# A change of order around two expert routers and one attention head, with twelve added matmuls

## What was changed

In short: the split of the down weights on ScalarE goes from slots 25 to 28 to slots 19 to 22. For tiles 0 and 1, the first expert product of a slot stands between the two scores on TensorE, and its activation between the two exponentials on ScalarE. Odds and shared activations of router 0 stand between the exponentials of slot 23; its ranks are computed after the second maximum of slot 24. Router 1 is computed in one piece in slot 41, and the shared expert's activations follow in slot 42. Two vector instructions are merged into one in two places. Three matmuls of no use (388 columns, into bank 5) are added in each of slots 23 to 26. In step 1 of the second attention the reciprocals of head 0 and the low part of the values go behind the turning of head 1.

```diff
KEYS_LATE_AT = [9, 10, 11, 12]
 QUERIES_LATE_AT = 13
-DOWN_SPLIT_AT = SHARED_AT[0] + 3
-HEADS_SPLIT_AT = [DOWN_SPLIT_AT + N_GROUPS, DOWN_SPLIT_AT + N_GROUPS + 1, SHARED_AT[1] + 2, SHARED_AT[1] + 3]
+DOWN_SPLIT_AT = SHARED_AT[0] - 3
+HEADS_SPLIT_AT = [SHARED_AT[0] + 3 + N_GROUPS, SHARED_AT[0] + 4 + N_GROUPS, SHARED_AT[1] + 2, SHARED_AT[1] + 3]
...
     chain.step(dve.tensor_tensor(r["ge"][:], other, mine, ALU.is_ge))
     chain.done()
-    for t in range(n):
-        chain.step(dve.tensor_tensor(r["ge"][:, t, :, :], r["ge"][:, t, :, :], before[:], ALU.mult))
+    chain.step(dve.tensor_tensor(r["ge"][:], r["ge"][:], before[:].unsqueeze(1).to_broadcast([P, n, E, E]), ALU.mult))
     chain.done()
...
-def normalized(dve, chain, r, dst, v):
+def normalized(dve, chain, r, dst, v, times=1.0):
     chain.step(dve.tensor_reduce(r["sum"][:], v, AX.X, ALU.add))
...
     chain.step(dve.reciprocal(r["rsum"][:], r["sum"][:]))
     chain.done()
-    return dve.tensor_tensor(dst, v, over_experts(r["rsum"][:], r["tiles"]), ALU.mult)
+    return dve.scalar_tensor_tensor(out=dst, in0=v, scalar=times, in1=over_experts(r["rsum"][:], r["tiles"]),
+                                    op0=ALU.mult, op1=ALU.mult)
...
         act.activation(kT[rows, g, 2 * P * p:2 * P * (p + 1)], a_ps_kT[p][rows, :], ACT.Copy).then_inc(kT_ready, 1)
-    def a_scalar_unit(act, n):
+    def a_scalar_unit(act, n, between):
         u, h = unit_of(n)
         for k in range(2):
+            if k == 1:
+                between()
             if a_real(n):
...
         act.activation(b_hT[0][:, k.start:k.stop, :], b_ps_t[g % 2][:, 0:len(k), :], ACT.Copy).then_inc(hT_hi, 1)
+    def b_first_silu(act, n):
+        for t, e in experts_in(n)[:1]:
+            if t < 2:
+                b_silu(act, t, e)
+
     def b_scalar_steps(act, n):
-        for t, e in steps_in(n):
-            if e < E:
+        for m, (t, e) in enumerate(experts_in(n)):
+            if t >= 2 or m > 0:
                 b_silu(act, t, e)
...
             b_high_hT(act, NT - 1, g)
+    def b_shared_silus(act, u):
+        for t in range(2 * u, 2 * u + 2):
+            b_silu(act, t, E)
+
     def ab_scalar(act):
+        def between_exps(n):
+            if n == SHARED_AT[0] + 1:
+                b_odds(act, 0)
+                b_shared_silus(act, 0)
+            b_first_silu(act, n)
+
         for n in range(N_SLOTS):
...
                 if n == VALUES_AT[u] + 1:
                     a_scalar_zT(act, u)
-            a_scalar_unit(act, n)
+            a_scalar_unit(act, n, lambda: between_exps(n))
             if n in KEYS_LATE_AT:
...
                 if n == SHARED_AT[u] - 1:
                     b_high_xT(act, u)
-                if n == SHARED_AT[u] + 1:
-                    b_odds(act, u)
-                    for t in range(2 * u, 2 * u + 2):
-                        b_silu(act, t, E)
+            if n == SHARED_AT[1]:
+                b_odds(act, 1)
             b_scalar_steps(act, n)
+            if n == SHARED_AT[1] + 1:
+                b_shared_silus(act, 1)
             if DOWN_SPLIT_AT <= n < DOWN_SPLIT_AT + N_GROUPS:
...
             chain.done()
             chain.step(dve.reciprocal(r["p"][:], r["e"][:]))
+            chain.done()
+
+        def shared():
             for k in range(2):
                 b_hidden(dve, chain, 2 * u + k, E)
-            chain.done()
+
+        def ranks():
+            expert_ranks(dve, chain, r, before)
...
             chain.step(of_top_k(dve, r, r["e"][:], r["p"][:]))
             chain.done()
-            chain.step(normalized(dve, chain, r, r["w"][:], r["e"][:]))
+            chain.step(normalized(dve, chain, r, r["w"][:], r["e"][:], 0.5 if u == 0 else 1.0))
             chain.done()
-            if u == 0:
-                chain.step(dve.tensor_scalar(r["w"][:], r["w"][:], 0.5, None, ALU.mult))
-                chain.done()
-
-        return [logits, odds, lambda: expert_ranks(dve, chain, r, before), weights]
+
+        return {"logits": logits, "odds": odds, "shared": shared, "ranks": ranks, "weights": weights}
...
                 if n == SHARED_AT[u]:
                     b_low_xT(dve, u)
-                if n == SHARED_AT[u] + 1:
-                    router[u][0]()
-                if n == SHARED_AT[u] + 2:
-                    router[u][2]()
+            if n == SHARED_AT[0] + 1:
+                router[0]["logits"]()
+            if n == SHARED_AT[0] + 2:
+                router[0]["shared"]()
...
                 if n == VALUES_AT[u]:
                     a_vector_z(dve, chain, u)
-                if n == SHARED_AT[u] + 1:
-                    router[u][1]()
+            if n == SHARED_AT[0] + 1:
+                router[0]["odds"]()
             if n == VALUES_AT[0] + 2:
...
             if n == SHARED_AT[1]:
                 c_consts(dve, chain)
-            for u in range(HALVES):
-                if n == SHARED_AT[u] + 2:
-                    router[u][3]()
+                router[1]["logits"]()
+                router[1]["odds"]()
+            if n == SHARED_AT[0] + 2:
+                router[0]["ranks"]()
+                router[0]["weights"]()
             b_vector_steps(dve, chain, n, pieces)
+            if n == SHARED_AT[1]:
+                router[1]["ranks"]()
+                router[1]["weights"]()
+            if n == SHARED_AT[1] + 1:
+                router[1]["shared"]()
         for g in range(N_GROUPS):
...
             b_down(pe, *DOWN_SLOTS[n - 1])
+    def beside_scores(n):
+
+        return [(t, e) for t, e in experts_in(n)[:1] if t < 2]
+
     def ab_tensor(pe):
...
             else:
                 a_scores(pe, n, (1,))
+                for t, e in beside_scores(n):
+                    b_gate_up(pe, t, e)
                 a_scores(pe, n + 1, (0,))
...
                 if n == SHARED_AT[u] - 1:
                     b_turn_x(pe, u)
+            if SHARED_AT[0] < n <= SHARED_AT[0] + 4:
+                a_keep_clock(pe, 3, kT[:, 0, 0:QKV0], 5)
             if VALUES_AT[0] < n < SHARED_AT[0]:
...
             if n == QUERIES_LATE_AT:
                 a_turn_late_queries(pe)
-            for t, e in steps_in(n):
+            for t, e in steps_in(n)[len(beside_scores(n)):]:
                 b_gate_up(pe, t, e)
...
             if s >= 1:
                 cross_part(s, 0)
-            invert(s - 1, 0)
-            invert(s - 1, 1)
+            if s != 1:
+                invert(s - 1, 0)
+                invert(s - 1, 1)
             low_pT(s - 2, 0)
             low_z(s - 3)
-            if s >= 1:
+            if s >= 2:
                 low_v(s)
...
             if s in (1, 2):
                 rotate_rest(s)
+            if s == 1:
+                invert(0, 0)
+                invert(0, 1)
+                low_v(1)
             if s == H1:
                 normalize_last(0)
                 normalize_last(1)
```

## The computation

```python
x = x + attn0(layernorm(x))      # 16 heads of 16, 4 key groups, float16, causal
x = x + ffn0(layernorm(x))       # below
x = x + attn1(layernorm(x))      # 16 heads of 128, rotary, causal, float32
x = x + ffn1(layernorm(x))       # 8 experts, top 2, exact gelu

def ffn0(x):
    shared = silu(x @ Wg_s) * (x @ Wu_s) @ Wd_s
    probs = sigmoid(x @ Wr + br + rb)             # 8 experts
    top_v, top_i = top_k(probs, 2)
    w = one_hot_sum(top_i, top_v / sum(top_v))
    return shared + sum(w[..., e:e+1] * (silu(x @ Wg[e]) * (x @ Wu[e]) @ Wd[e]) for e in range(8))
```

## Where the time went without the edit

| what | value |
|---|---|
| time of the kernel, median of 3 (lowest, highest) | 364.83 us (362.5, 388.95) |
| time of the profiled execution | 363.35 us |
| its span on the slowest core (all cores) | 361.6 us (357.5 to 361.6) |
| mean granted TensorE clock of the cores, share of full | 0.972 to 0.994 |
| TensorE matmuls busy, slowest core | 329.3 us (91%) |
| VectorE busy | 280.2 us (77%) |
| ScalarE busy | 241.0 us (67%) |
| GpSimd busy | 166.7 us (46%) |
| TensorE's share of the chain of work that ended last | 64% |
| VectorE's share of that chain | 19% |

### Its profile

The page is one execution under the profiler, slowest core; times in us unless marked ns, Lnnn a source line. Parts: engine busy times, 40 slices in busy tenths (PEclk is TensorE's granted clock), DMA queues, the critical chain, the costliest instruction groups (busy, mean ns, idle before and its releaser), DMA issues.

```text
span 361.6 us, 6781 instructions; the slowest of 8 cores (357.5 to 361.6 us)
## 1 busy us (share of the span) xinstructions
PE 329.3 (91%) x2191; PEld 270.8 (75%) x2191; DVE 280.2 (77%) x770; ACT 241.0 (67%) x537; POOL 166.7 (46%) x146
## 2 busy tenths in 40 slices
PE   7978775887998999988999999999999999898995
PEld 2456454766888999966888988888988888785885
DVE  5989978567557746889878888988888988746886
ACT  2778643773225324767988888888888778876842
POOL 5289750562005100166467655457655429223544
PEclk9899989699699999999999999999999999999999
DMA  4599933243500000065452212344422122000001
GB/s 108 179 331 194 251 82 86 62 78 70 204 0 3 1 2 0 18 188 175 151 173 58 59 40 66 80 110 116 112 49 56 43 47 61 0 2 0 1 3 58
DMA packets 27430, 29.97 MB, mean 83 GB/s; under 512 B 17954, under 2 KB 19204, under 8 KB 27268
## 3 DMA queue, kind: packets, MB, share of 16 engines
q1 hardware_dynamic: 27396, 29.55, 30.8%
HBM read 17.48 MB, written 0.52 MB: 50 GB/s over the span
## 4 chain that ended last, share of the span: by engine, by line
PE 64%; DVE 19%; ACT 8%; issue 5%; DMA 2%; SPq 0%; DVEq 0%; ACTq 0%
PE bank L1778 11%; PE bank L1862 9%; PE bank L1893 8%; PE bank L1913 6%; PE bank L1297 6%; PE bank L1828 6%; PE bank L1880 5%; PE bank L1325 4%; DVE a_nmax L809 3%; PE bank L2279 2%; ACT a_probs L720 2%; DVE b_hid L1130 2%; PE bank L1312 1%; DVE c_cross L1656 1%; PE bank L2254 1%
## 5 line engine op out<-in xcount | busy, mean ns | idle before, releaser
L1520 POOL TENSOR_TENSOR c_turn<-c_raw,cosT 128x512 f32<-128x512 f32 (+1 forms) x32 | 44.9, 1406 | 90.3 <-ACT c_raw L1550 86.4
L1478 POOL TENSOR_TENSOR c_w_lo<-c_w_raw,c_high 128x512 fp32r<-128x512 f32 x32 | 49.5, 1553 | 31.2 <-ACT c_high L1472 31.2
L1893 PE MATMUL bank<-c_pT,c_v 128*128 128x512 f32 (+2 forms) x192 | 46.4, 354 | 0.0
L1778 PE MATMUL bank<-c_xT,c_high 128*128 128x512 f32 (+2 forms) x160 | 44.3, 365 | 0.4 <-issue 0.4
L1862 PE MATMUL bank<-c_qkT 128*128 128x128 f32 (+3 forms) x128 | 40.4, 437 | 4.5 <-issue 2.2
L720 ACT ACTIVATE a_probs<-bank,a_nmax 128x128 f16<-128x128 f32 (+1 forms) x64 | 31.6, 526 | 18.4 <-DVE a_nmax L809 17.9
L265 DVE CUSTOM_DVE_ANT_0 bank<-bank,causal 128x128 f32<-128x128 f32 (+1 forms) x64 | 30.9, 503 | 12.2 <-PE bank L1862 12.2
L1567 ACT ACTIVATE c_probs<-bank,c_nmax 128x128 f32<-128x128 f32 (+1 forms) x64 | 33.8, 528 | 6.8 <-DVE c_nmax L265 5.4
L1297 PE MATMUL bank<-b_gu_hi,b_xT 128*128 128x352 f32 x128 | 36.3, 343 | 1.7 <-DVE b_hid L1130 1.7
L1674 DVE TENSOR_TENSOR c_qkT<-c_turn,c_cross 128x512 f32<-128x512 f32 (+1 forms) x32 | 34.2, 1068 | 0.6
L1702 DVE TENSOR_TENSOR c_pT<-bank,c_pT 128x512 fp32r<-128x512 f32 (+1 forms) x64 | 30.8, 481 | 4.1 <-ACT c_pT L1581 4.1
(11 more groups left out here) (288 smaller groups left out, 869.6 us busy)
## 6 DMA issues: line engine op xcount, KB each, us to landing
c_cross<-c_raw SPq DMA_DIRECT2D x60, 128.0 KB, 2.3
c_w_raw<-in_c SPq DMA_DIRECT2D x2, 2048.0 KB, 17.9
c_w_raw<-in_c SPq DMA_DIRECT2D x4, 1024.0 KB, 5.1
b_gu_raw<-in_b SPq DMA_DIRECT2D x2, 1408.0 KB, 16.7
b_dn_raw<-in_b SPq DMA_DIRECT2D x1, 1664.0 KB, 21.1
d_up_raw<-in_d SPq DMA_DIRECT2D x4, 256.0 KB, 3.4
d_dn_raw<-in_d SPq DMA_DIRECT2D x4, 256.0 KB, 3.3
xres<-x SPq DMA_DIRECT2D x4, 128.0 KB, 3.4
```

Of the source, the lines that this page charges most:

```text
L1478: pool.tensor_tensor(head_low(h)[:, cols], head_raw(h)[:, cols], head_high(h)[:, cols].bitcast(F32), ALU.subtract).then_inc(w_lo, 1)
L1520: pool.tensor_tensor(turn[:, j, cols], raw[:, h % 2, j, cols], cosT[:, cols], ALU.mult).then_inc(qk_cos[j], 1)
L1778: last = pe.matmul(dst[:, tokens], head_part(a, h, at + c * HD1, HD1), c_xT[m][:, c, tokens], start=(k == 0), stop=(k == 3 * NC - 1))
L1893: last = pe.matmul(c_ps_z[:, j * P:S], v[a][:, (h // 2) % 2, j, (h % 2) * HD1:(h % 2 + 1) * HD1], c_pT[m][:, T_AT[j]:T_AT[j + 1]], start=( ...
```

## A guess before measuring

From about 54 to 88 us, the loop of scores, maxima and exponentials with VectorE's waits was taken to set the pace. Gains 1.2 + 3 + 0.5 + 0.7 + 0.8 + 0.5 = 6.7 us from some 364 gave 358.5 us, range 353.5 to 364.0.

## On the chip

The edit cost 0.63% of the run time.

The changed kernel takes 365.93 us (median of 15 runs, lowest 364.56) where the kernel before takes 363.64 us (15 runs beside them, lowest 361.90). The ratio is 1.0063 with a 95% interval of 1.0048 to 1.0077: slower by about 2.3 us. The profiled execution has a span of 364.6 us on its slowest core, core 7 (360.8 to 364.6 us); before it was 361.6 us on core 4.

What follows compares the result with a forecast made beforehand.

Steps and rivals of the forecast that it cites:

- the four splits leave a crowded stretch, I count 0.5 us net: Slots 19 to 22: the down weights' four ScalarE splits of 1.06 us leave this crowded stretch, gaining 0.5 us net.
- the extra matmuls fill idle time, half of 1.5 us, 0.7 us: TensorE, 66 to 70 us: added matmuls fill idle time; a held clock makes 4.00 us 2.5; half counted, 0.7 us.
- the expert product and its activation moved forward: Expert slots: product ahead of the next scores brings its activation early, 0.3 us off waits in ten slots, 3 us.
- Router 0 gains what was forecast: First router: odds and shared activations between exponentials remove VectorE's 0.86 us wait; with merged instructions about 1.2 us.
- The second router: Second router: earlier weights remove TensorE's 0.84 us hold-up by the first weighted expert, counted as 0.8 us.
- Head 1's turning: Second attention: 0.67 us of VectorE work and two reciprocals leave from ahead of awaited maxima, 0.5 us gain.
- The rival named: Expert slots: ScalarE splits and expert product delay exponentials some 0.3 us in 14 slots, clock still drops, 369 us; chance unstated.

## Looking back

### Why the prediction was wrong

The forecast was 358.5 us and a faster kernel; the changed kernel took 365.93 us, 0.63% more than the kernel before (interval 0.48 to 0.77%).

**The main cause** is two costs of some 3 us each, which outweigh what the new order wins: the early split of the down weights put work of GpSimd beside the first router on VectorE, and the twelve added matmuls moved TensorE's fetches of instructions onto transfers that are waited for, which is 1.9 us of what they cost. With the split of the down weights put back in slots 25 to 28 the kernel took 363.01 us, with the twelve matmuls of no use taken out 362.78 us, and with both 359.43 us, a ratio to before of 0.9906 (0.9878 to 0.9934). That is 0.9 us above the forecast, in part by luck: the loop in it won 1.5 us more than forecast, and two later stages lost 3.5 us that were not in the sum.

**The step that failed first: "the four splits leave a crowded stretch, I count 0.5 us net".** Only ScalarE was looked at. ScalarE does have the room (three splits take 1.05 us and the fourth 0.41 us, not 1.06 us each). But GpSimd makes the low part of each piece as soon as ScalarE has made the high part, so moving the split moved 7.8 us of GpSimd's work from between 65 and 76 us to between 53.6 and 61.4 us, beside the first router on VectorE. There a comparison of two operands took 2.16 us in place of 0.28 us, and the router's stage 12.29 us in the mean of the eight cores, in place of 10.00; with the split put back alone it took 8.83 us. The early split alone, made in the kernel before, cost 2.5 us (ratio 1.0070, 1.0047 to 1.0094). The maxima on VectorE, which read one operand from PSUM, kept their 0.56 and 0.69 us beside the same work of GpSimd. The Trainium skill, "SBUF — State Buffer", section "SBUF: two separate sides", says that a VectorE instruction with two operands from SBUF and a GpSimd instruction that reads SBUF take a shared pair of ports under an exclusive lock, and that the later one is fully blocked. By that rule the trace agrees: on all eight cores the first comparison ended 0.14 to 0.15 us behind the end of a GpSimd subtraction, and on the slowest one the first operation of two operands behind the last subtraction took 0.29 us. The one-operand addition that took 0.74 us in place of 0.18 us (up to 2.36 us on the others) ended the same way, 0.03 to 0.04 us behind a subtraction. It falls under the rule's other case only if it ran in a mode with two ports, which the profile doesn't show.

**The second: "the extra matmuls fill idle time, half of 1.5 us, 0.7 us".** Beside the slow router they didn't hold the clock: in the mean of the eight cores it was granted at 0.85 and 0.64 of full speed in 62 to 66 and 66 to 70 us with them, and at 0.71 and 0.59 without. With the split put back they did hold it, at 1.00 on all eight cores, where without them it fell to 0.57 to 0.62 in 62 to 66 us on five. But the loop of maxima and exponentials was only 0.2 us shorter for it (17.53 against 17.75 us), where the forecast counted 0.7 us. And they cost 3.0 us. Of that, 1.9 us is no work at all: with their weight loads they are 24 instructions, and those put TensorE's fetch of the next instructions onto the very transfer for which everything waits at the end of the expert slots. That transfer landed in 4.0 to 5.1 us in place of 2.4 us on all eight cores. On the four slowest cores of the profiled execution another fetch hit the swap of head 2 in the second attention (3.9 to 4.3 us in place of 2.3), and they lost 1.6 to 2.0 us more; on the four cores without a fetch there it landed in time. With the later code moved on by 128 instructions, and nothing else changed, the last transpose landed in 2.4 us, the stage before head 2 was back at 3.9 us in the mean, and the kernel took 363.75 us (ratio 1.0010). The other 1.1 us is the difference between that kernel and the one without the matmuls; the stages of the two put 0.55 us of it in the loop and 0.46 us at the last transpose, whose queue was further behind. How much of it is the matmuls' own time was not separated.

**The loop was sized about right, but its end was not followed.** The forecast for the expert product and its activation moved forward was 0.3 us in each of ten slots, 3 us. The loop of maxima and exponentials became 3.85 us shorter. With both costs out it became 4.5 us shorter, and even then the last transpose's stage was 1.8 us and the following one 1.7 us longer than before. Each slot issues two transposes of the probabilities, of 1.23 us each, one behind the other on one queue, so that queue can't keep up with slots of less than 2.5 us. From slot 25 to slot 31 a slot took 3.3 us in the kernel before and 2.7 us in the changed one (19.6 and 16.1 us between the last exponentials of these slots, core 7, over six slots); 3.3 us left that queue time to catch up, 2.7 us hardly any. In the kernel before the last transpose was issued 0.03 us after its exponential, in the changed one 1.5 to 3.3 us after it; the 3.3 us are those of core 1, whose slots took 2.4 us. TensorE ran out of expert products and idled from 86 to 90 us. Behind that the clock was still at 0.50 and 0.69 from 94 to 102 us, where the kernel before was at 0.70 and 1.00. The 1232 ns for each of 32 transposes had been read before, and no term of the sum used them. That the queue itself is the floor is argued from its rows; no kernel with a quicker queue was run.

**What held.** Router 0 gains what was forecast, once GpSimd is out of its way: 8.83 us in place of 10.00, against 1.2 us forecast. The second router was forecast at 0.8 us and won 1.3 us. Head 1's turning was forecast at 0.5 us and won 0.4 us. With the whole early part taken out, these later parts gave 362.27 us (ratio 0.9965). The new order of the early part won 2.1 us net of what the transposes' queue took back, read between that kernel and the one with both costs out (359.43 us).

**The rival named** (later exponentials by 0.3 us in each of 14 slots, 369 us) was on the right side for the wrong reason: the exponentials came earlier, and what they fed was late.

### What to carry to other kernels

Before a step is moved on one engine, follow what it releases on the others: the cost here was on an engine that the moved instruction never touches. Before a loop is made faster, divide its period by what each transfer queue issues in it; a queue with 2.5 us of work in a slot of 3.3 us becomes the limit after one good change. And when a few added instructions change a time by more than they can take, test whether it is their place: add instructions where they cost nothing, and see if the loss moves.

### What the runs showed of the hardware

A small transfer of the kernel lands late when a fetch of instructions runs beside it, as if both used the same DMA engines. The trace shows 18 packets of 16,384 bytes on a queue of their own in the kernel before. In that kernel, in the changed one and in the one with its code moved on, the transposes under way at one of them took 3.9 us to land in the median and 5.9 us at most, in place of 2.4 us, and the next issue on the queue often took 1.7 to 3.8 us in place of 1.2 us. The Trainium skill, "Runtime: NRT & Kernel Launch", section "Instruction fetch mechanics", says that an engine's instructions are refilled by DMA in blocks of 16 KiB, 256 instructions, and that crossing a block is mostly hidden. The size agrees with the packets here. Hidden it is not where the transfer beside it is waited for: moving the code on by 128 instructions gave back 1.9 us here, and the measurement decides.

Two engines beside each other showed a cost for the one that comes second: 2.42 us for a comparison of 0.28 us, beside GpSimd subtractions of 2.4 us.
